# Feed-forward of a gated cross-attention block: two buffers for the turned intermediate, norm factor and bf16 conversion moved ahead, and the down projection split behind three chunks

## What was changed

The turned intermediate gets two buffers, each with a semaphore for each half. `hf`, `sg` and the banks of the up projection get four buffers, the down result two. The ends of several waits move with them. GpSimd makes the norm factor (`hidden_rstd`) ahead of the first `weighted` of a step. ScalarE converts (`hidden_int`) right behind `hidden_round`, ahead of the second square and the fourth silu. TensorE does the 16 down matmuls as 5, 5 and 6, behind the first, second and third chunk. VectorE keeps its order.

```diff
@@ -997,13 +997,13 @@
         xc = sb("xc", [P, 2, D], F32)
         xq = sb("xq", [P, 2, D], BF16)
         xT = sb("xT", [P, 2, KD, P], BF16)
-        sg = sb("sg", [P, 2, CH], F32)
-        hf = sb("hf", [P, 2, CH], F32)
+        sg = sb("sg", [P, NC, CH], F32)
+        hf = sb("hf", [P, NC, CH], F32)
 
         z = sh.r["k"][:, 0, :].bitcast(F32).rearrange("p (b n) -> p b n", b=2)
         junk = sb("junk", [P, 2, CH], BF16)
         hq = sh.r["q"][:, 0, 0:2 * I].bitcast(BF16).rearrange("p (b n) -> p b n", b=2)
-        hT = sb("hT", [P, KI, P], BF16)
+        hT = sb("hT", [P, 2, KI, P], BF16)
         cst = sb("cst", [P, 3], F32)
         xdq = sb("xdq", [P, 2, 2], F32)
         gsb = sb("gsb2", [P, 2], F32)
@@ -1012,7 +1012,7 @@
         xst = sb("xst", [P, 2, 16], F32)
         hst = sb("hst", [P, 2, 24], F32)
         ps = [ctx.enter_context(nc.psum_tensor(f"fps{i}", [P, 512], F32)) for i in range(8)]
-        Gp, Up, Yp = ps[0:2], ps[2:4], ps[6]
+        Gp, Up, Yp = ps[0:2], ps[2:6], ps[6:8]
 
         ydq_done = sem("ydq_done")
         lnw_in, gate_in, gate_tanh = sem("lnw_in"), sem("gate2_in"), sem("gate2_tanh")
@@ -1022,7 +1022,8 @@
         xT_in = [sem(f"xT_in{slot}") for slot in range(2)]
         g_done, u_done, silu_done, h_done, sq_done, z_done = (sem(n) for n in ("g_done", "u_done", "silu_done", "h_done", "sq_done", "z_done"))
         hs_done = {n: sem(f"h_{n}") for n in ("max", "sum", "veps", "rstd", "allmax", "clip", "inv", "scale", "dq", "round", "int")}
-        hT_in, y_done, y_out, stored = (sem(n) for n in ("hT_in", "fy_done", "fy_out", "stored"))
+        y_done, y_out, stored = (sem(n) for n in ("fy_done", "fy_out", "stored"))
+        hT_in = [[sem(f"hT_in{slot}{half}") for half in range(2)] for slot in range(2)]
         block = ctx.enter_context(nc.Block())
 
         x1_tiles = x1.rearrange("(t p) d -> t p d", p=P)
@@ -1053,6 +1054,10 @@
             step(TILES, 0, (0, 0, 0, 1, 1))
             step(TILES + 1, 1, (0, 0, 0, 0, 1))
 
+        def h_landed(t, i):
+
+            return 8 * t + (16 if i == 0 else 8)
+
         def x_landed(t, i):
 
             return 8 * t + (16 if i == 0 else 8)
@@ -1078,10 +1083,10 @@
                 sp.dma_start_transpose(xT[:, i, :, :], xq[:, i, :]).then_inc(xT_in[i], 16)
 
             def turn_h(t, i):
-                wait(sp, y_done, t)
+                wait(sp, y_done, t - 1)
                 for half in range(2):
                     wait(sp, hs_done["int"], 2 * t + half + 1)
-                    sp.dma_start_transpose(hT[:, half * 8:half * 8 + 8, :], hq[:, i, half * I // 2:(half + 1) * I // 2]).then_inc(hT_in, 16)
+                    sp.dma_start_transpose(hT[:, i, half * 8:half * 8 + 8, :], hq[:, i, half * I // 2:(half + 1) * I // 2]).then_inc(hT_in[i][half], 16)
 
             turn_x(0, 0)
             for t in range(TILES + 2):
@@ -1126,14 +1131,14 @@
                 wait(pool, h_done, n + 1)
                 if c == 0:
                     wait(pool, hs_done["int"], 2 * (t - 1))
-                nc.gpsimd.tensor_tensor(z[:, i, c * CH:(c + 1) * CH], hf[:, c % 2, :], lnw[:, c * CH:(c + 1) * CH], ALU.mult).then_inc(z_done, 1)
+                nc.gpsimd.tensor_tensor(z[:, i, c * CH:(c + 1) * CH], hf[:, c, :], lnw[:, c * CH:(c + 1) * CH], ALU.mult).then_inc(z_done, 1)
 
             def step(t, i, has=(1, 1, 1, 1, 1)):
                 x2, x1_, now, last, _ = has
+                if last:
+                    hidden_rstd(t - 1, 1 - i)
                 if now:
                     weighted(t, i, 0)
-                if last:
-                    hidden_rstd(t - 1, 1 - i)
                 if x2:
                     quant_x(t + 2, i)
                 if now:
@@ -1166,22 +1171,23 @@
                 if c == 0:
                     wait(act, hs_done["sum"], t - 1)
                 wait(act, sq_done, n - 1)
-                nc.scalar.activation(junk[:, c % 2, :], hf[:, c % 2, :], ACT.Square, accum_out=hst[:, i, 4 + c:5 + c]).then_inc(sq_done, 1)
+                nc.scalar.activation(junk[:, c % 2, :], hf[:, c, :], ACT.Square, accum_out=hst[:, i, 4 + c:5 + c]).then_inc(sq_done, 1)
 
             def hidden_int(t, i):
                 wait(act, hs_done["round"], t + 1)
-                wait(act, hT_in, 32 * (t - 1))
                 for half in range(2):
+                    if not isinstance(t, int) or t >= 2:
+                        wait(act, hT_in[i][half], h_landed(t - 2, i))
                     cols = slice(half * I // 2, (half + 1) * I // 2)
                     nc.scalar.activation(hq[:, i, cols], z[:, i, cols], ACT.Copy, bias=-MAGIC).then_inc(hs_done["int"], 1)
 
             def silu(t, i, c):
                 n = NC * t + c
                 wait(act, g_done, n + 1)
-                wait(act, h_done, n - 1)
+                wait(act, h_done, n - NC + 1)
                 if c == 0:
                     wait(act, xs_done["dq"], 2 * t + 2)
-                nc.scalar.activation(sg[:, c % 2, :], Gp[c % 2][:, :], ACT.Silu, scale=xdq[:, i, 0:1]).then_inc(silu_done, 1)
+                nc.scalar.activation(sg[:, c, :], Gp[c % 2][:, :], ACT.Silu, scale=xdq[:, i, 0:1]).then_inc(silu_done, 1)
 
             def step(t, i, has=(1, 1, 1, 1, 1)):
                 _, x1_, now, last, last2 = has
@@ -1195,12 +1201,10 @@
                     silu(t, i, 2)
                 if last:
                     hidden_round(t - 1, 1 - i)
+                    hidden_int(t - 1, 1 - i)
                 if now:
                     square(t, i, 1)
                     silu(t, i, 3)
-                if last:
-                    hidden_int(t - 1, 1 - i)
-                if now:
                     square(t, i, 2)
 
             run(act, step)
@@ -1256,9 +1260,9 @@
                 n = NC * t + c
                 wait(dve, silu_done, n + 1)
                 wait(dve, u_done, n + 1)
-                wait(dve, z_done, n - 1)
-                wait(dve, sq_done, n - 1)
-                nc.vector.scalar_tensor_tensor(hf[:, c % 2, :], Up[c % 2][:, :], xdq[:, i, 1:2], sg[:, c % 2, :],
+                wait(dve, z_done, n - NC + 1)
+                wait(dve, sq_done, n - NC + 1)
+                nc.vector.scalar_tensor_tensor(hf[:, c, :], Up[c][:, :], xdq[:, i, 1:2], sg[:, c, :],
                                                ALU.mult, ALU.mult).then_inc(h_done, 1)
 
             def z_max(t, i, c):
@@ -1295,7 +1299,7 @@
             def result(t, i):
                 slot = x1t[:, bass.ds(t % XS, 1), :].rearrange("p a d -> p (a d)")
                 wait(dve, y_done, t + 1)
-                nc.vector.scalar_tensor_tensor(slot, Yp[:, :], hst[:, i, 15:16], slot, ALU.mult, ALU.add).then_inc(y_out, 1)
+                nc.vector.scalar_tensor_tensor(slot, Yp[i][:, :], hst[:, i, 15:16], slot, ALU.mult, ALU.add).then_inc(y_out, 1)
 
             def step(t, i, has=(1, 1, 1, 1, 1)):
                 x2, x1_, now, last, last2 = has
@@ -1350,31 +1354,32 @@
                 n = NC * t + c
                 if c == 0:
                     wait(pe, xT_in[i], x_landed(t, i))
-                for w, bank, gone, done in ((wgT, Gp, silu_done, g_done), (wuT, Up, h_done, u_done)):
-                    wait(pe, gone, n - 1)
+                for w, bank, gone, count, done in ((wgT, Gp[c % 2], silu_done, n - 1, g_done), (wuT, Up[c], h_done, n - NC + 1, u_done)):
+                    wait(pe, gone, count)
                     for k in range(KD):
-                        last = nc.tensor.matmul(bank[c % 2][:, :], xT[:, i, k, :], w[:, k, c * CH:(c + 1) * CH], start=(k == 0), stop=(k == KD - 1))
+                        last = nc.tensor.matmul(bank[:, :], xT[:, i, k, :], w[:, k, c * CH:(c + 1) * CH], start=(k == 0), stop=(k == KD - 1))
                     last.then_inc(done, 1)
 
-            def down(t):
-                wait(pe, y_out, t)
-                wait(pe, hT_in, 32 * (t + 1))
-                for k in range(KI):
-                    last = nc.tensor.matmul(Yp[:, :], hT[:, k, :], wdT[:, k, :], start=(k == 0), stop=(k == KI - 1))
-                last.then_inc(y_done, 1)
+            def down(t, i, ks):
+                if ks[0] == 0:
+                    wait(pe, y_out, t - 1)
+                for k in ks:
+                    if k % (KI // 2) == 0:
+                        wait(pe, hT_in[i][k // (KI // 2)], h_landed(t, i))
+                    last = nc.tensor.matmul(Yp[i][:, :], hT[:, i, k, :], wdT[:, k, :], start=(k == 0), stop=(k == KI - 1))
+                if ks[-1] == KI - 1:
+                    last.then_inc(y_done, 1)
 
             for j in range(3):
                 pe.wait_ge(sh.wT_in[j], 64)
 
             def step(t, i, has=(1, 1, 1, 1, 1)):
                 _, x1_, now, last, last2 = has
-                if now:
-                    gate_up(t, i, 0)
-                if now:
-                    gate_up(t, i, 1)
-                    gate_up(t, i, 2)
-                if last2:
-                    down(t - 2)
```

(5 more changed lines are left out.)

## What the kernel has to compute

```python
# 16 x 256 rows of 512; attention first, then the feed-forward (the part the change touches)
x = x + tanh(g_xattn[0]) * xattn(layernorm(x), ctx, Wq, Wk, Wv, Wo)
x = x + tanh(g_ffn[0]) * ffn(layernorm(x), w_gate, w_up, w_down, ln_weight)

def ffn(x, w_gate, w_up, w_down, ln_weight):           # w_gate, w_up: 2048 x 512, w_down: 512 x 2048
    h = silu(bit_linear(x, w_gate)) * bit_linear(x, w_up)
    h = ln_weight * (h * rsqrt(mean(h * h, -1) + 1e-6))
    return bit_linear(h, w_down)

def bit_linear(x, w):      # both sides rounded: x to 8 bits by the row's maximum, w to -1, 0, 1 by its mean
    s = 127 / max(max(abs(x), -1), 1e-5);  t = 1 / max(mean(abs(w)), 1e-5)
    return einsum((clip(round(x * s), -128, 127) / s), (clip(round(w * t), -1, 1) / t))
```

## Baseline

| what | value |
|---|---|
| time, median of 3 runs | 2195.45 us (2192.42 to 2196.92) |
| profiled execution: time, span | 2194.96 us, 2193.2 us |
| start of `hidden_round` in three successive steps | 1994.12, 2005.62, 2017.12 us |
| last two tiles: `hidden_round` starts | 2165.09, 2174.21 us |
| last two down projections start | 2174.87, 2184.66 us (5.20 and 5.30 us long) |
| steady stretch of 23.00 us from 1981: PE, DVE, ACT, POOL busy | 21.66, 18.95, 17.46, 16.94 us |
| transposes of the intermediate (L1084), issue to landing | 3.1 to 3.4 us, 1.28 us in the queue each |
| whole span: PE, DVE, ACT, POOL busy | 2037.8, 1524.6, 997.9, 337.7 us |

### Its profile

How to read it: one execution, slowest core, us unless ns; L and a number is a source line. 1 busy time by engine, 2 the same in 40 slices (tenths; PEclk the granted TensorE clock), 3 DMA queues, 4 the chain that set the end, 5 groups by cost and what they waited for, 6 DMA issues and landing times. The chain is left out here.

```text
span 2193.2 us, 38794 instructions
## 1 busy us (share of the span) xinstructions
PE 2037.8 (93%) x13792; PEld 1345.5 (61%) x13824; DVE 1524.6 (70%) x3902; ACT 997.9 (46%) x2288; POOL 337.7 (15%) x388
## 2 busy tenths in 40 slices
PE   1389999999999999999999999999999959999997
PEld 0156777777777777777777777777777733333332
DVE  2577666666667676677777777777666648888884
ACT  4544344343343343443433434334333327777775
POOL 0000000000000000000000000000000017777774
PEclk9699999999999999999999999999999979999999
DMA  7433344444433444354544444554442443444443
GB/s 264 144 95 59 73 93 91 90 92 90 101 83 97 83 97 87 92 115 101 126 102 116 107 107 113 113 111 104 80 101 59 104 128 68 99 108 103 105 96 79
DMA packets 522964, 223.53 MB, mean 102 GB/s; under 512 B 469936, under 2 KB 474032, under 8 KB 522672
## 3 DMA queue, kind: packets, MB, share of 16 engines
q1 hardware_dynamic: 522800, 221.36, 43.6%
HBM read 87.03 MB, written 23.07 MB: 50 GB/s over the span
## 5 line engine op out<-in xcount | busy, mean ns | idle before, releaser
L546 ACT ACTIVATE QK<-ps 128x512 f16<-128x512 f32 x256 | 152.9, 597 | 967.3 <-PE ps L877 967.3
L888 PE MATMUL ps<-w_v,xcT 128*128 128x512 f16 x1536 | 377.1, 383 | 71.3 <-DVE w_v L691 48.5
L877 PE MATMUL ps<-xcT,w_q 128*128 128x256 f16 x3072 | 378.5, 273 | 20.7 <-DVE w_q L691 20.7
L877 PE MATMUL ps<-xcT,w_k 128*128 128x256 f16 x3072 | 377.8, 273 | 0.0
L923 PE MATMUL ps<-w_o,OT 128*128 128x512 f16 x1536 | 375.9, 381 | 0.0
L877 PEld LDWEIGHTS ps<-xcT,w_q 128*128 128x128 f16 x3072 | 301.1, 98 | 110.8 <-DVE w_q L691 21.2
L877 PEld LDWEIGHTS ps<-xcT,w_k 128*128 128x128 f16 x3072 | 300.9, 98 | 35.1
L777 DVE SCALAR_TENSOR_TENSOR QK<-ps,QK 128x512 f16<-128x512 f32 x256 | 176.8, 691 | 194.7 <-ACT QK L546 194.7
L554 ACT ACTIVATE Pf<-ps,nb_,bscl 128x256 f32<-128x256 f32 x512 | 283.6, 562 | 40.6 <-DVE nb_ L757 40.2
L888 PEld LDWEIGHTS ps<-w_v,xcT 128*128 128x128 f16 x1536 | 149.8, 99 | 208.6 <-issue 69.2
L923 PEld LDWEIGHTS ps<-w_o,OT 128*128 128x128 f16 x1536 | 151.0, 98 | 180.6 <-issue 3.5
(11 more groups left out here) (107 smaller groups left out, 1870.0 us busy)
## 6 DMA issues: line engine op xcount, KB each, us to landing
xraw<-in_x_dram SPq DMA_DIRECT2D x16, 512.0 KB, 4.2
craw<-in_ctx_dram SPq DMA_DIRECT2D x16, 512.0 KB, 3.8
VO<-in_L_xattn_Wo_dram SPq DMA_DIRECT2D x8, 1024.0 KB, 6.1
resid<-in_x_dram SPq DMA_DIRECT2D x16, 512.0 KB, 4.2
PT<-Ps SPq DMA_TRANSPOSE x512, 2.5
x<-resid SPq DMA_DIRECT2D x16, 512.0 KB, 3.0
VO<-in_L_ffn_w_gate_dram SPq DMA_DIRECT2D x32, 256.0 KB, 3.0
VO<-in_L_ffn_w_up_dram SPq DMA_DIRECT2D x32, 256.0 KB, 2.9
```

What stands on the lines that cost most here:

```text
L877: done = nc.tensor.matmul(QKp[i % 2][:, side * S:(side + 1) * S], w[:, pw, kt, i * P:(i + 1) * P], xcT[:, par, side, pm, kt, :], start=(kt ...
L888: done = nc.tensor.matmul(bank[:, :], xcT[:, par, 1, pm, kt, t * P:(t + 1) * P], w_view["v"][:, pw, kt, group * 512:(group + 1) * 512], st ...
```

## Measured

The kernel now needs 2.4% more time.

The change took 2248.19 us median (2246.68 to 2249.25) against 2193.93 us for the kernel before, a ratio of 1.0243 (95% interval 1.0228 to 1.0258), +54.3 us. The profiled execution has a span of 2246.3 us against 2193.2 us.

What follows compares the result with a forecast made beforehand. The prediction took the lengthened ring through GpSimd, 12.93 us a step against 11.50 us, as the bound: +40 us over some 28 steps and about -6 us at the end gave 2230 us, range 2214 to 2243 us.

Steps and rivals of the forecast that it cites:

- main step: Feed-forward: norm factor and conversion move onto the ring through GpSimd, which then sets the step, about 1.43 us longer.
- +40 us in the steps: Feed-forward: each step grows by about 1.43 us over some 28 steps that still prepare an input.
- The sum of the ring: Feed-forward: the links of the ring through GpSimd, from its last weighted product round again, sum to 12.93 us a step.
- What set the old step: Feed-forward before: a ring over ScalarE and VectorE sets 11.50 us; GpSimd's ring of 10.5 us is hidden.
- The step that failed: Feed-forward, TensorE: earlier landing and split down projection only shorten its waits, which then no longer count; no cost given.
- The gain at the end: Kernel's end: second buffer starts the last down projection some 4 us sooner, overlapping its second landing; about -6 us.
- The strongest rival of the forecast: Feed-forward: GpSimd's ring does not close; removed TensorE stalls (0.6 to 0.8 us a step) and tail show; about 2167 us; faster 0.09.

## Looking back

### Why the prediction was right in its main step and wrong in the size

The change made the kernel slower by 54.3 us. The forecast was 2230 us, range 2214 to 2243 us, made up of +40 us in the steps and -6 us at the end; the time of 2248.19 us lies above the range. Between the two spans the difference is 53.1 us, 19.1 us more than the sum forecast: 8.0 us from steps at TensorE's low clock, 6.8 us from the first and the last two steps, 2.1 us less gained at the end, 1.4 us more in the ring, 0.8 us at the start.

**The main cause of the outcome is a ring of waits through GpSimd's fixed order.** The fourth silu lets VectorE make the fourth product, GpSimd weighs it, rounds the next input (two instructions), makes the norm factor, weighs the next tile's first product; VectorE then makes maximum and scale, and ScalarE rounds, converts, squares, and makes the next fourth silu. The change put the norm factor (0.54 us) and the conversion (1.91 us) into it. At full clock a step takes 12.98 us instead of 11.50 us: +41.4 us over 28 steps, of the 53.1 us between the two spans. With the norm factor alone put back, steps fell to 12.46 us and the time to 2228.25 us. With all three orders put back and only the buffers kept, the steps were 11.50 us again; the earlier conversion added to that made them 12.46 us. With the down projection in one piece again, the steps stayed at 12.99 us (2240.21 us), and one more edit there, GpSimd's input rounding ahead of the last product, brought them to 12.43 us (2222.05 us), although ScalarE's order stayed as it was. The Trainium skill, in *GPSIMD Engine Reference*, section 3.1 (Elementwise), says that a two-input operation takes GpSimd about 2.6 cycles an element, and that an f32 add of 2048 columns takes it 4497 ns, 1.96 times VectorE's time; a quarter of it, as an estimate for 512 columns, is 1.12 us. The trace has 1.27 us for 512 columns, against VectorE's 0.75 us for its own product of the same size, a ratio of 1.7: near the page's, and above its quarter. Two such products stand in the ring.

**The sum of the ring held.** The ring of one step was forecast at 12.93 us, and +40 us over 28 steps; one step read off the trace sums to 12.97 us, and the 28 steps gave +41.4 us. One link was longer than taken: the conversion starts 2.21 us after the rounding, not 2.00 us, as it must wait for the rounding to finish where the square could start while it drained. The handovers from silu to product to weighted product, 0.11 us instead of the 0.25 us assumed, and a few hundredths elsewhere made up for most of it.

**What set the old step was misread, without harm to the sum.** The forecast took the old step for a ring over ScalarE and VectorE, with GpSimd's ring hidden below it at 10.5 us. The trace of the kernel before has a chain without a gap that leaves ScalarE out:

```profile
1993.87 0.21 DVE L1293 TENSOR_SCALAR hst<-hst 128x1 f32<-128x1 f32 x1
...
1994.49 0.19 POOL L1107 TENSOR_TENSOR xst<-xst,cst 128x1 f32<-128x1 f32 x1 [1.18 <-DVE xst L1227]
...
1995.33 2.51 POOL L1129 TENSOR_TENSOR w_k<-hf,lnw 128x512 f32<-128x512 f32 x2
...
1996.64 0.69 DVE L1266 TENSOR_REDUCE hst<-w_k 128x1 f32<-128x512 f32 x1 [0.43 <-POOL w_k L1129]
...
1996.73 0.67 ACT L1184 ACTIVATE sg<-fps,xdq 128x512 f32<-128x512 f32 x1
...
1998.61 0.75 DVE L1261 SCALAR_TENSOR_TENSOR hf<-fps,xdq,sg 128x512 f32<-128x512 f32 x1
...
2005.37 0.21 DVE L1293 TENSOR_SCALAR hst<-hst 128x1 f32<-128x1 f32 x1
```

On VectorE the row's scale (L1293) is followed by the statistics of a coming input; GpSimd goes on with these (L1107) and then makes its second weighted product, the first of the two at 1995.33. VectorE takes the maximum of that, adds the result, makes the input's scale and then the fourth product (1998.61). Behind it come GpSimd's weighting and input rounding, the next first weighted product and the next scale: 11.50 us. The fourth silu had ended at 1997.40, so the link from silu to product had about 1.2 us to spare. That is why moving 0.54 and 1.91 us ahead, with the 0.21 us of the later conversion start, lengthened the step by 1.48 us and not by 2.66 us. It also means, as an estimate from these rows, that the norm factor moved alone would have made the step about 12.0 us; no run had it alone.

**The step that failed: that the earlier landing and the dealt out down projection would only shorten TensorE's waits, which then would no longer count.** The waits grew: in the kernel before, TensorE's matmuls stood idle for at most 0.6 us ahead of a landing (1900 to 2150 us of the trace), and now for 2.4 us in most steps. And they did count. With the down projection dealt out behind the first chunk, each landing of the turned intermediate stands ahead of the second and third chunks, whose results ScalarE needs before its next rounding. That is a second ring. In the change it takes about 12.1 us at full clock, under the 12.98 us of GpSimd's. It can be read where the input rounding has ended and this ring sets the pace, from one issue of the transposes to the next, 12.13 us:

```profile
2212.54 2.61 SPq L1089 DMA_TRANSPOSE hT<-w_q  x2
...
2215.89 1.24 PE L1369 MATMUL fps<-VO,hT 128*128 128x512 bf16 x5 [2.37 <-DMA hT<-w_q]
...
2220.84 0.69 ACT L1190 ACTIVATE sg<-fps,xdq 128x512 f32<-128x512 f32 x1 [1.51 <-PE fps L1360]
...
2221.42 2.08 ACT L1166 ACTIVATE w_k<-w_k,cst,hst 128x2048 f32<-128x2048 f32 x1
...
2224.67 2.61 SPq L1089 DMA_TRANSPOSE hT<-w_q  x2
```

But in 17 of the 28 middle steps TensorE sat idle for 2.35 to 2.54 us ahead of the landing, and in ten of these its granted clock fell to 0.50 in the first five down matmuls or right behind them (mean 0.66 over the 5 us from the landing). At worst the five took 2.31 us instead of 1.25 us. The step then took 13.63 to 13.84 us: +8.0 us, without which the time would have been about 2240 us, inside the range. With the down projection in one piece the clock still fell (16 matmuls in 5.31 us instead of 3.63 us), no step grew by it, and the time was 8.0 us less (2240.21 us). The Trainium skill, in *TensorE: Matmul & The Clock Gate*, Part 1 (The HAM clock gate), says that half rate is the default state and that activity releases it; the traces here agree with the two levels, 0.50 and 1.00 in stretches of 3 us.

**The first and last steps were left out of the sum.** The first step took 14.65 us against 10.75 us; the last two took 21.96 us against 19.10 us. Together that is +6.8 us. With the down projection in one piece the first step took 12.90 us. The other 1.75 us go with TensorE's wait of 4.86 us for the first landing and the low clock behind it (0.57 over the 8 us from 1828).

**The gain at the end was counted partly twice.** The second buffer was to give 6 us, 4 us by an earlier start of the last down projection and some more by its overlap with the second half's landing. It gave 3.94 us: the start moved from 10.45 to 6.57 us after the last rounding, and the overlap is how it could start that early, not a gain beside it. The last down projection took 5.30 us as before, where the run with only the buffers had it at full clock in 3.61 us and gained 5.5 us at the end.

**The strongest rival of the forecast, that the ring would not close and the time would be about 2167 us, did not come true.** Nor does the dealt out projection do good by itself. Alone with the buffers, it took 2256.82 us, with steps of about 13.1 us and, in ten of 28, 14.5 to 14.7 us. Its ring is then longer, since the conversion and so the transposes come about 1 us later. The parts of the change do not add up: with the dealt out projection kept, taking the two other moves back makes the kernel slower still. Of the parts that were run, only the buffers help: with them alone the kernel took 2189.24 us, 0.9964 of the time before (0.9952 to 0.9975).

What lets the clock stay up in some steps and not in others stays open. The length of the wait ahead of the landing alone does not decide it: the clock fell behind ten waits of 2.35 to 2.49 us and stayed up behind seven of 2.38 to 2.54 us.

### What to carry to other kernels

In a software pipeline of engines with fixed orders, add up every ring of waits that comes back to its start one step later, not only the busy engine's time: a move that ends one engine's wait sooner can lengthen another ring, and here 0.5 us and 1.9 us moved ahead turned a ring of about 10.5 us, under a step of 11.5 us, into one of 13. Slack is read at the link where the ring waits for another engine's order, here VectorE's, and not from an engine's idle time. Before matmuls that depend on a fresh DMA landing are moved forward in TensorE's order, check what stands behind them: a landing of 3.2 us ahead of the chunks that feed the next transpose makes a ring of its own. Where TensorE stands in a ring that is nearly as long as the step, sum it at the lower clock too.

### What the runs showed of the hardware that was not expected

- In the change, the granted clock fell to 0.50 behind ten of 17 waits of 2.35 to 2.54 us on TensorE, and behind none of 11 waits of 1.44 to 1.70 us. With the norm factor put back, it fell behind one of 28 waits of 1.46 to 2.01 us.
- An instruction that must wait for the one just before it on its own engine started 2.20 to 2.24 us after it on ScalarE in most steps (rounding of 2048 columns, 2.09 us long) and 2.12 to 2.13 us in the first three and the last three, where one that does not need its result started 2.00 us after.
- On GpSimd the subtraction that writes bf16 took 1.50 us for 512 columns, the multiply and add that writes f32 0.69 us. The two differ in operation and in output type, and no run parts these.
